# A three-stage transformer block on eight cores: layer 1 in two pairs of tiles, the second pair beside the first attention

## The diff under test

Layer 1 now runs for the pair C0, O0 and then for the pair O1, C1. An iteration takes two chunks for two tiles: 2 x 256 columns fill one PSUM bank, so there are twelve iterations for a pair, and 24 in all as before, but 512 columns wide on the other engines. C1's six units with their transposes are gone; only layer 2 has units, twelve of them. The second pair's iterations lie between the steps of the attention of O0. The up product has two PSUM slots instead of three, and the split hidden product two instead of three; two tiles share one accumulator bank; three banks are free for all else from the beginning. GpSimd makes the remainders of four weight chunks beside the first one (1, 2, 4, 7) where it had nine, and VectorE makes the other nineteen and that of the attention's weights, twenty in all, beside the projection's. The projection's weights have a place of their own and are loaded at once. Routing weights are made per pair. All step lists are new. The diff is cut to its core.

```diff
--- before.py
+++ after.py
-FRONT = (C0, O0, O1)
-FT = len(FRONT) * P
-UNITS = [(1, C1, j) for j in range(NJ)] + [(2, t, j) for t in OWN_TILES for j in range(NJ)]
+PAIRS = ((C0, O0), (O1, C1))
+FN = len(PAIRS[0])
+FT = FN * P
+PER = 2
+NB_P = CH // PER
+BLOCKS_1 = len(PAIRS) * NB_P
+UNITS = [(2, t, j) for t in OWN_TILES for j in range(NJ)]
 N_UNITS = len(UNITS)
 LAST_OF = {(layer, t): n for n, (layer, t, j) in enumerate(UNITS)}
 FIRST_OF = {(layer, t): n for n, (layer, t, j) in reversed(list(enumerate(UNITS)))}
 
-HURRIED = (LAST_OF[1, C1], N_UNITS - 1)
-U_SLOTS = 3
-H_SLOTS = 3
+U_SLOTS = 2
+H_SLOTS = 2
 
 
...
+PE_ORDER = [
...
+    ("warm", 17), ("warm", 19), ("logits", 0), ("warm", 18), ("warm", 20), ("warm", 23), ("G", 0), ("warm", 22), ("spread", 0), ("warm", 21),
+    ("warm", 24), ("warm", 26), ("warm", 25), ("U", 0), ("warm", 27), ("G", 1), ("U", 1), ("warm", 29), ("turn", "1", 2), ("warm", 28), ("G", 2),
+    ("U", 2), ("turn", "1", 3), ("G", 3), ("U", 3), ("G", 4), ("D", 0), ("G", 5), ("D", 1), ("U", 4), ("D", 2), ("D", 3), ("G", 6), ("logits", 1),
+    ("U", 5), ("U", 6), ("G", 7), ("D", 4), ("D", 5), ("G", 8), ("U", 7), ("U", 8), ("G", 9), ("D", 6), ("D", 7), ("G", 10), ("U", 9), ("D", 8),
+    ("U", 10), ("G", 11), ("spread", 1), ("D", 9), ("U", 11), ("G", 12), ("D", 10), ("D", 11), ("G", 13), ("U", 12), ("turn", "a", 0), ("G", 14),
+    ("U", 13), ("qkv", 0), ("turn", "a", 1), ("qkv", 1), ("U", 14), ("kt", 0), ("G", 15), ("qt", 1, 0, 0), ("kt", 1), ("D", 12), ("s", 1, 0),
...
+    ("G", 18), ("st", 1, 0, 1), ("s", 1, 13), ("av", 1, 0, 0), ("D", 15), ("s", 1, 14), ("st", 1, 1, 0), ("s", 1, 15), ("G", 19), ("st", 1, 1, 1),
+    ("D", 16), ("U", 18), ("qt", 1, 1, 1), ("U", 19), ("st", 1, 2, 0), ("av", 1, 0, 1), ("av", 1, 1, 0), ("st", 1, 2, 1), ("av", 1, 1, 1), ("G", 20),
+    ("st", 1, 3, 0), ("st", 1, 3, 1), ("av", 1, 2, 0), ("D", 17), ("G", 21), ("back", 1, 0), ("av", 1, 2, 1), ("av", 1, 3, 0), ("av", 1, 3, 1),
+    ("D", 18), ("back", 1, 1), ("U", 20), ("turn", "y", 1), ("G", 22), ("proj", 1), ("D", 19), ("U", 21), ("U", 22), ("G", 23), ("turn", "2", 1),
+    ("D", 20), ("U", 23), ("logit", "2", 1), ("begin gate", 0), ("D", 21), ("gate", 0), ("D", 22), ("D", 23), ("begin up", 0), ("begin gate", 1),
+    ("gate", 1), ("up", 0), ("turn", "a", 2), ("turn", "a", 3), ("qkv", 2), ("qkv", 3), ("hidden", 0), ("begin gate", 2), ("begin up", 1), ("up", 1),
...
+    ("av", 2, 2, 2), ("st", 2, 3, 1), ("hidden", 3), ("st", 2, 3, 2), ("av", 2, 2, 3), ("av", 2, 3, 0), ("begin up", 4), ("st", 2, 3, 3), ("up", 4),
+    ("av", 2, 3, 1), ("av", 2, 3, 2), ("av", 2, 3, 3), ("back", 2, 1), ("begin gate", 5), ("gate", 5), ("turn", "y", 2), ("begin down", 3),
+    ("proj", 2), ("begin up", 5), ("up", 5), ("hidden", 4), ("down", 3), ("turn", "2", 2), ("begin gate", 6), ("logit", "2", 2), ("gate", 6),
+    ("begin up", 6), ("hidden", 5), ("begin gate", 7), ("gate", 7), ("up", 6), ("begin down", 4), ("down", 4), ("begin gate", 8), ("hidden", 6),
+    ("begin up", 7), ("gate", 8), ("up", 7), ("begin down", 5), ("down", 5), ("begin up", 8), ("hidden", 7), ("begin gate", 9), ("up", 8),
+    ("gate", 9), ("begin down", 6), ("down", 6), ("begin up", 9), ("hidden", 8), ("begin gate", 10), ("gate", 10), ("up", 9), ("begin down", 7),
+    ("down", 7), ("begin gate", 11), ("begin up", 10), ("hidden", 9), ("up", 10), ("gate", 11), ("begin down", 8), ("begin up", 11), ("down", 8),
...
+DVE_ORDER = [
+    ("stats", "1", 0), ("stats", "1", 1), ("norm", "1", 0), ("norm", "1", 1), ("turn", "1", 0), ("turn", "1", 1), ("tops", 0), ("route", 0),
+    ("split lo", 3), ("gate it", 0), ("stats", "1", 2), ("stats", "1", 3), ("split lo", 5), ("norm", "1", 2), ("split lo", 6), ("norm", "1", 3),
+    ("up it", 0), ("gate it", 1), ("up it", 1), ("split lo", 8), ("gate it", 2), ("split lo", 9), ("turn", "1", 2), ("gate it", 3), ("split lo", 10),
+    ("turn", "1", 3), ("up it", 2), ("lo it", 0), ("lo it", 1), ("gate it", 4), ("split lo", 11), ("up it", 3), ("lo it", 2), ("split lo", 12),
+    ("split lo", 13), ("split lo", 14), ("up it", 4), ("lo it", 3), ("split lo", 15), ("gate it", 5), ("lo it", 4), ("split lo", 16),
+    ("split lo", 17), ("gate it", 6), ("up it", 5), ("up it", 6), ("lo it", 5), ("tops", 1), ("gate it", 7), ("lo it", 6), ("split lo", 18),
+    ("route", 1), ("split lo", 19), ("gate it", 8), ("up it", 7), ("lo it", 7), ("split lo", 20), ("gate it", 9), ("split lo", 21), ("up it", 8),
...
 POOL_ORDER = [
-    ("stats", "1", 0), ("stats", "1", 1), ("first lo", 0), ("stats", "1", 2), ("first lo", 1), ("pool lo", 1), ("pool lo", 2), ("pool lo", 3),
-    ("first lo", 2), ("gate it", 0), ("pool lo", 4), ("gate it", 1), ("gate it", 2), ("gate it", 3), ("gate it", 4), ("pool lo", 7), ("gate it", 5),
-    ("gate it", 6), ("pool lo", 10), ("stats", "1", 3), ("gate it", 7), ("gate it", 8), ("pool lo", 16), ("gate it", 9), ("gate it", 10),
-    ("gate it", 11), ("pool lo", 13), ("gate it", 12), ("gate it", 13), ("gate it", 14), ("gate it", 15), ("pool lo", 19), ("gate it", 16),
-    ("gate it", 17), ("gate it", 18), ("gate it", 19), ("gate it", 20), ("gate it", 21), ("gate it", 22), ("gate it", 23), ("weigh", 0),
-    ("stats", "a", 0), ("stats", "a", 1), ("weigh", 1), ("stats", "a", 2), ("weigh", 2), ("weigh", 3), ("weigh", 4), ("weigh", 5), ("stats", "2", 1),
-    ("weigh", 6), ("stats", "a", 3), ("weigh", 7), ("weigh", 8), ("weigh", 9), ("weigh", 10), ("weigh", 11), ("stats", "2", 2), ("weigh", 12),
-    ("weigh", 13), ("weigh", 14), ("weigh", 15), ("weigh", 16), ("weigh", 17),
+    ("stats", "1", 0), ("first lo", 0), ("stats", "1", 1), ("first lo", 1), ("first lo", 2), ("pool lo", 1), ("pool lo", 2), ("pool lo", 4),
+    ("stats", "1", 2), ("stats", "1", 3), ("pool lo", 7), ("gate it", 0), ("gate it", 1), ("gate it", 2), ("gate it", 3), ("gate it", 4),
+    ("gate it", 5), ("gate it", 6), ("gate it", 7), ("gate it", 8), ("gate it", 9), ("gate it", 10), ("gate it", 11), ("gate it", 12),
+    ("stats", "a", 0), ("gate it", 13), ("stats", "a", 1), ("gate it", 14), ("gate it", 15), ("gate it", 16), ("gate it", 17), ("gate it", 18),
+    ("gate it", 19), ("gate it", 20), ("gate it", 21), ("gate it", 22), ("stats", "2", 1), ("gate it", 23), ("weigh", 0), ("stats", "a", 2),
+    ("stats", "a", 3), ("weigh", 1), ("weigh", 2), ("weigh", 3), ("weigh", 4), ("weigh", 5), ("stats", "2", 2), ("weigh", 6), ("weigh", 7),
+    ("weigh", 8), ("weigh", 9), ("weigh", 10), ("weigh", 11),
 ]
...
-EARLY = 4
-
-ACC = {C0: 2, O0: 1, O1: 0, C1: 0}
-TENANT = {(1, C1): ("add", 1, O1), (2, O0): ("add", 1, O0), (2, O1): ("add", 1, C1)}
+EARLY = 2
+
+ACC = {t: n for n, tiles in enumerate(PAIRS) for t in tiles}
+TENANT = {(2, O0): ("add", 1, O0), (2, O1): ("add", 1, C1)}
...
-        bank = [ps(f"bank{b}") for b in range(BANKS - 1)] + [acc[ACC[C0]]]
-        u_slots = (u_ps, t_ps, bank[0])
+        acc = [ps(f"acc{b}") for b in range(len(PAIRS))]
+        bank = [ps(f"bank{b}") for b in range(BANKS)]
+        u_slots = (u_ps, t_ps)
...
+        def chunks_of(m):
+
+            return [PER * (m % NB_P) + n for n in range(PER)]
+
+        def tile_acc(layer, t):
+            return acc[ACC[t]][:, C * PAIRS[ACC[t]].index(t):][:, 0:C] if layer == 1 else acc[ACC[t]][:, 0:C]
...
-            sp.dma_start(X[:, FRONT[0], :], x[FRONT[0]]).then_inc(x_in[FRONT[0]], 16)
+            sp.dma_start(X[:, C0, :], x[C0]).then_inc(x_in[C0], 16)
             for n, arrived in enumerate(first_in):
                 sp.dma_start(w_in[:, 0, third(n)], w_chunks[0][:, third(n)]).then_inc(arrived, 16)
-                if n == 0:
-                    sp.dma_start(X[:, FRONT[2], :], x[FRONT[2]]).then_inc(x_in[FRONT[2]], 16)
-            for p in range(1, 4):
+            for p in range(1, 6):
                 load(p)
-            sp.dma_start(X[:, C1, :], x[C1]).then_inc(x_in[C1], 16)
-            for p in range(4, PROJ_PIECE):
+            for t in PAIRS[1]:
+                sp.dma_start(X[:, t, :], x[t]).then_inc(x_in[t], 16)
+            for p in range(6, N_PIECES):
...
+                elif name in ("G", "U"):
                     m, = at
-                    pe.wait_ge(*is_split(m))
-                    pe.wait_ge(gated, m)
-                    chunk(g_ps[:, 0:FT], m, 0, slice(0, FT)).then_inc(g_full, 1)
-                elif name == "U":
-                    m, = at
-                    if m - U_SLOTS < EARLY:
+                    part, dst, full = (0, g_ps, g_full) if name == "G" else (1, u_slots[m % U_SLOTS], u_full)
+                    if name == "G":
+                        pe.wait_ge(gated, m)
+                    elif m - U_SLOTS < EARLY:
                         wait(pe, glu_done, m - U_SLOTS + 1)
                     else:
                         pe.wait_ge(h_lo_done, m - U_SLOTS + 1)
-                    if m == 0:
+                    if name == "G" and m == NB_P:
+                        pe.wait_ge(xt_lo_done, max(WHOLE["turn", "1", t] for t in PAIRS[1]))
```

(175 more changed lines are left out.)

39 lines of the change are left out of this document (10 added, 29 removed), and 97 rows, old and new, of tables (ACT_ORDER, DVE_ORDER, PE_ORDER).

## The computation

```python
def ffn(x):                                   # E=32 experts, I=96, top 8
    p = softmax(x @ gate_w.T)
    vals, idx = top_k(p, 8)
    R = zeros.at[rows, idx].set(vals / vals.sum(-1, keepdims=True))
    g = einsum('th,eih->eti', x, Wg)
    u = einsum('th,eih->eti', x, Wu)
    out = einsum('eti,ehi->eth', silu(g) * u, Wd)
    return einsum('te,eth->th', R, out)

x = x + 0.5 * ffn(layernorm(x))
x = x + attn(layernorm(x))                    # 16 heads of 16, 4 key heads, rope, causal
x = x + 0.5 * ffn(layernorm(x))
```

## The kernel as it stood

| | us |
|---|---|
| median of 3 runs | 245.39 (245.13 to 257.06) |
| the profiled execution's own time | 244.33 |
| span of its slowest core | 242.5 (cores: 240.3 to 242.5) |
| PE busy | 221.7 (91%) |
| PEld busy | 185.2 (76%) |
| DVE busy | 162.6 (67%) |
| ACT busy | 110.1 (45%) |
| POOL busy | 83.7 (35%) |
| HBM read | 11.14 MB, most of it in the first 38 us |

### Profiler output for the unedited kernel

The page is one execution under the profiler, slowest core; times in us unless marked ns, Lnnn a source line. Parts: engine busy times, 40 slices in busy tenths (PEclk is TensorE's granted clock), DMA queues, the critical chain, the costliest instruction groups (busy, mean ns, idle before and its releaser), DMA issues.

```text
span 242.5 us, 3754 instructions; the slowest of 8 cores (240.3 to 242.5 us)
## 1 busy us (share of the span) xinstructions
PE 221.7 (91%) x1305; PEld 185.2 (76%) x1305; DVE 162.6 (67%) x396; ACT 110.1 (45%) x231; POOL 83.7 (35%) x76
## 2 busy tenths in 40 slices
PE   5999896999999999987799988989989988999995
PEld 1698796989999999865687657866757757778895
DVE  2347975857877856477889487668998776346352
ACT  3267643645544242127375951332379952232220
POOL 8276976477343533230022023131020113043220
PEclk9999999999999999999999999999999999999999
DMA  6999990000000000000010000000000000000001
GB/s 151 289 323 329 330 321 11 4 0 0 0 3 0 0 3 1 0 4 0 0 43 4 0 17 30 0 0 0 3 0 1 0 3 1 0 0 3 0 0 43
DMA packets 5618, 11.64 MB, mean 48 GB/s; under 512 B 736, under 2 KB 2400, under 8 KB 5600
## 3 DMA queue, kind: packets, MB, share of 16 engines
q1 hardware_dynamic: 5168, 11.14, 14.7%
q10 hardware_dynamic: 432, 0.26, 0.4%
HBM read 11.14 MB, written 0.26 MB: 47 GB/s over the span
## 4 chain that ended last, share of the span: by engine, by line
PE 66%; DVE 11%; ACT 9%; issue 5%; POOL 5%; DMA 1%; DVEq 1%; ACTq 0%
PE g_ps L441 3%; PE g_ps L453 3%; PE u_ps L441 3%; PE u_ps L443 3%; PE u_ps L442 3%; PE g_ps L455 3%; PE g_ps L454 3%; PE g_ps L443 3%; PE acc L524 3%; PE g_ps L442 3%; PE acc L471 3%; PE acc L473 3%; PE acc L472 3%; PE acc L526 2%; PE acc L525 2%
## 5 line engine op out<-in xcount | busy, mean ns | idle before, releaser
L1022 POOL TENSOR_TENSOR hid<-hid,R 128x512 f32<-128x512 f32 x18 | 24.4, 1354 | 100.0 <-DVE hid L824 85.3
L1014 POOL TENSOR_TENSOR hid<-hid,spread 128x384 f32<-128x384 f32 x20 | 25.0, 1251 | 27.6 <-DVE hid L806 27.6
L680 ACT ACTIVATE hid<-g_ps 128x384 f32<-128x384 f32 x24 | 11.8, 491 | 27.7 <-PE g_ps L455 25.0
L792 DVE TENSOR_TENSOR prob_lo<-prob,prob_hi 128x512 fp32r<-128x512 f32 x24 | 18.9, 801 | 7.4 <-ACT prob L776 7.1
L662 ACT ACTIVATE h_hi<-t_ps 128x512 fp32r<-128x512 f32 (+1 forms) x25 | 14.2, 566 | 18.5 <-PE t_ps L434 14.2
L524 PE MATMUL acc<-w_hi,h_hi 128*128 128x256 f32 x72 | 20.6, 286 | 0.9 <-DVE h_lo L792 0.9
L696 ACT ACTIVATE hid<-g_ps 128x512 f32<-128x512 f32 x18 | 10.8, 600 | 22.3 <-PE g_ps L443 16.4
L806 DVE SCALAR_TENSOR_TENSOR hid<-hid,g_ps 128x384 f32<-128x384 f32 x24 | 13.2, 550 | 11.1 <-ACT hid L680 10.9
L471 PE MATMUL acc<-w_hi,h_hi 128*128 128x256 f32 x72 | 20.6, 286 | 0.0
L792 DVE TENSOR_TENSOR h_lo<-t_ps,h_hi 128x512 fp32r<-128x512 f32 (+1 forms) x25 | 16.2, 649 | 6.4 <-ACT h_hi L662 6.3
L525 PE MATMUL acc<-w_lo,h_hi 128*128 128x256 f32 x72 | 20.1, 279 | 0.0
(11 more groups left out here) (208 smaller groups left out, 634.1 us busy)
## 6 DMA issues: line engine op xcount, KB each, us to landing
w_in<-in_w SPq DMA_DIRECT2D x23, 384.0 KB, 11.7
X<-in_x SPq DMA_DIRECT2D x3, 128.0 KB, 4.6
w_in<-in_w SPq DMA_DIRECT2D x3, 128.0 KB, 4.5
qkv_in<-in_qkv SPq DMA_DIRECT2D x1, 384.0 KB, 15.6
qkv_in<-in_proj SPq DMA_DIRECT2D x1, 256.0 KB, 3.0
mask<-in_mask SPq DMA_DIRECT2D x1, 256.0 KB, 2.6
out_y<-X SPq DMA_DIRECT2D x2, 128.0 KB, 1.7
X<-in_x ACTq DMA_DIRECT2D x1, 128.0 KB, 3.2
```

The source lines that it names most:

```text
L792: return v.tensor_tensor(dst, src, hi.bitcast(F32), ALU.subtract)
L1014: tt(h, h, spread, ALU.mult).then_inc(weighted, 1)
L1022: tt(h, h, R[:, t:t + 1, :].broadcast_to([P, IC, E]), ALU.mult).then_inc(weighted, 1)
```

## Timing with the edit

Run time went up by 3.7%.

The changed kernel took 253.95 us (median of four, 253.6 to 254.12) beside 245.26 us for the kernel before: ratio 1.0369, 95% interval 1.0321 to 1.0417. It is slower, outside the predicted range and on the other side.

What follows compares the result with a forecast made beforehand. TensorE was taken to bound the kernel from 20 to 150 us, VectorE close behind and pacing the first pair. The sum 245.4 - 2 (transposes) - 3 (idle time) = 240.4 gave 240.5 us, 8 times in 10 between 233 and 249.

Steps and rivals of the forecast that it cites:

- Matmuls of 256 columns cost about nothing more than wide ones, 0.12 us a step: Dense stretch: 256-column matmuls start 0.12 us apart, 384-column ones 0.17; 75 us for 24 chunks before, 52 for the first pair.
- VectorE sets the first pair's pace and it ends near 76 us: First pair: VectorE needs 56 us against TensorE's 52; attention 1 starts near 76 us instead of at 101.
- 4 us for VectorE over the whole pair: First pair: about 4 us lost because VectorE needs 56 us against TensorE's 52.
- The second pair gives about 3 us back in the holes of the first attention: Attention 1: 52 us of second-pair matmuls lie between its short steps; 3 of TensorE's 4.2 idle us come back.
- Leaving out the six units of C1 and their 24 transposes gives 2 us: Layer 1: the 24 transposes of C1's six units and their waits go, saving about 2 us.
- The sum: Whole kernel: 245.4 - 2 - 3 = 240.4 us, from dropped transposes and refilled idle time.
- The way to the other side was a slack VectorE, 249 us: First pair: VectorE works 87% of the time, 56 us become 64, TensorE stands 8 us longer; about 249 us.
- slower 0.20: Whole kernel: chance 0.20 of being slower by over 2%, beside 0.46 faster by over 2% and 0.34 within 2%.

## Looking back

### Why the prediction was wrong

**Main cause.** The slower time is the granted clock of TensorE on pairs of cores, not the new order of work. In the comparison that gave 253.95 us each execution had two to four cores with a mean clock of 0.872 to 0.881 and spans of 248.8 to 252.3 us, while the other cores of the same executions, with the same program, took 234 to 238 us at 0.986 to 1.000. In three later groups of runs, each on a chip of its own, the unedited changed kernel took 238.0 to 239.9 us in nine executions without such a pair, and 252.6 to 254.2 us in five with one (none of four, two of four and three of six by chip, where the comparison had four of four). The kernel before had its one disturbed execution, 257.06 us, in 29 (its clocks are not known), the changed kernel nine in 18.

**What sets the clock off.** With zeros as layer 1's tokens in its matmuls, all instructions and waits kept, no core was limited in ten executions on two chips where the real data gave five in ten, and the time was 238.6 to 239.8 us. So the values that layer 1 multiplies have a part in it, and the pattern of instructions alone did not bring it in ten executions. The numbers are small: if the values had no part, chance would still deal the five this way in 1.6 to 1.9% of cases. That it is the switching load of the array is the reading that fits; no run measured a load. The Trainium skill, "TensorE: Matmul & The Clock Gate", Part 1, describes a peak-current limiter with a third clock of 13/16 which zero operands don't trip: the 0.81 of the rows and the zeros here agree.

Where it begins is read in two traces. The changed kernel on core 4 of the comparison, where the limit holds from 20 to 180 us (windows):

```profile
12.00:16.00 4.00, 1.84 (x12) 1.43 (x14) 3.61 (x10) 1.96 (x5) 1.83 (x2) 1.00 1.01 335
16.00:20.00 4.00, 4.00 (x34) 3.91 (x33) 3.08 (x9) 2.68 (x5) 3.27 (x3) 0.99 1.02 310
20.00:24.00 4.00, 1.73 (x11) 1.12 (x10) 3.91 (x5) 1.50 (x3) 2.39 (x3) 0.78 0.97 285
```

The kernel before on the same core number:

```profile
12.00:16.00 4.00, 3.95 (x27) 3.67 (x28) 2.43 (x13) 2.08 (x6) 3.58 (x2) 1.00 0.98 256
16.00:20.00 4.00, 4.00 (x23) 3.15 (x22) 3.19 (x6) 3.21 (x6) 2.79 (x3) 1.00 1.04 372
20.00:24.00 4.00, 3.43 (x19) 2.56 (x18) 2.51 (x5) 2.80 (x5) 2.79 (x3) 1.00 1.00 315
```

Before, TensorE is busy without a break from 12 to 20 us and only a little less after. Changed, it stands for half of 12 to 16 us, runs 34 matmuls in a burst of 4 us, and stands again. Five of the eight cores have 33 to 36 matmuls in that window at a granted clock of 0.99 or 1.00; the other three are at 0.50 to 0.62 there, after the standstill, and have 15 to 19. Of the four pairs only cores 4 and 5 had both cores in the full burst, and only they were limited at its end. The same holds in the limited trace with VectorE's doubled remainders: the pairs 2 and 3, and 6 and 7, had both cores in the full burst and were limited from 20 us on, the other two pairs had one core each at the lower clock and were not. It is not enough, though: in the three traces of the unedited kernel without a limit, four pairs had both cores in the full burst and stayed at full clock after it. So that this burst, rather than the dense run from 40 us on, starts the limit fits all three pairs that were limited at 20 us, but is argued only. Nor is it the only way in: the other pair of the comparison's trace, cores 0 and 1, was limited from 87 us on, amid the second pair and the first attention. Doubling VectorE's remainders of the hidden product, which makes TensorE wait in the first pair from 34 us on, left three of six executions limited, one of them from 20 us on, before the edit acts. No run moved the burst itself, so which part of the new order is at fault stays open.

**Step by step.** The steps of the forecast, judged at a full clock:

- *Matmuls of 256 columns cost about nothing more than wide ones, 0.12 us a step.* Right at the full clock, 168 matmuls in 20 us. This is the step that failed in the comparison: it took the step of the kernel before for granted on every core. At 0.81 it was 0.13 us, 152 matmuls in 20 us.
- *VectorE sets the first pair's pace and it ends near 76 us.* The end was right, the reason only for the first 40 us. The first addition to X, which follows the pair's last down product, started at 77.0 us on the slowest core of an execution at a full clock, and at 73.6 us on a full-clock core of the comparison. But from 40 to 60 us TensorE was busy 20.0 of 20 us and VectorE 17.2: TensorE set the pace there, and the time lost lay earlier, at the standstills before 40 us. These did end with VectorE: on that full-clock slowest core TensorE waited 1.7 us for the normalised rows, 2.9 us for a gate step and 0.9 us for a hidden remainder, 5.5 us in all, where the forecast had 4 us for VectorE over the whole pair. On core 5 of the comparison, limited from 20 us on, it started at 82.5 us. Its whole span was 252.3 us against 234.2 us.
- *The second pair gives about 3 us back in the holes of the first attention.* TensorE was busy 19.89 of the 20 us from 100 to 120 us, against 15.78 before. The first attention now starts some 23 us earlier (first score matmul at 92.4 us, before at 115.3), and its own hole came along: TensorE was busy 8.39 of 10 us from 80 to 90 us. So an estimated 2 to 3 us came back.
- *Leaving out the six units of C1 and their 24 transposes gives 2 us.* Not measured alone. The sum was 5 us for all, and at a full clock 6.0 us came (245.0 to 239.0 us on one chip, ratio 0.9741, interval 0.9696 to 0.9785).
- *The way to the other side was a slack VectorE, 249 us.* It was not VectorE: in the comparison its busy time was 164.1 us, as at the full clock. The 253.95 us lie beyond even this worst case because a lower clock had no term in the sum. The forecast looked for the risk in waits and left out the clock, as all 40 slices before the change showed it full. It also gave slower 0.20, where nine of 18 executions of the changed kernel were 252.6 us or more.

### What to carry to other kernels

Look at every core's clock and span before looking for a wait: a slowest core with other cores of the same program 6% quicker is not slow by its order of work. A new order of matmuls on all eight cores can bring a lower clock in some executions, here nine of 18, even where it is quicker at the full clock; time it on more than one chip and give the rate of limited executions beside the median. To tell whether the data has a part, keep every instruction and multiply zeros, beside the kernel with real data on the same chip: where that one is not limited either, the zeros say nothing.

### What the runs showed of the hardware

- Between the two levels of 1.2 and 2.4 GHz there is a granted clock of 0.81. It went by pairs of neighbouring cores (0 and 1, 2 and 3, 4 and 5, 6 and 7), not by whole dies: cores 4 and 5 had it with 6 and 7 at 0.986 and 0.993 in the same execution. The Trainium skill, "TensorE: Matmul & The Clock Gate", Part 1, has the whole die limited together; these rows differ from it.
- Once there, it stayed for much the same time wherever it began, and not for as long as a load lasted. On core 4 it held from 19.8 to 179.9 us, through a standstill of TensorE and the drop to 0.50 at 24 to 30 us; on core 0 of the same execution it came at 86.8 and ended at 246.2 us. On all eight limited cores of the two traces that have any, the stretch from onset to release is 159.2 to 160.1 us, whatever TensorE did in it. That it can last longer is seen in the one execution with mean clocks of 0.813 to 0.823. Windows of core 4, then of core 0, around the releases:

```profile
178.00:180.00 2.00, 1.68 (x9) 1.07 (x8) 1.71 (x5) 0.05 (x1) 0.00 (x0) 0.82 0.00 0
180.00:182.00 2.00, 1.38 (x8) 0.68 (x6) 1.83 (x7) 0.33 (x1) 0.00 (x0) 1.00 0.00 0
```

```profile
84.00:86.00 2.00, 2.00 (x19) 2.00 (x19) 1.93 (x8) 1.11 (x5) 0.76 (x1) 1.00 0.01 4
86.00:88.00 2.00, 1.59 (x13) 1.42 (x12) 1.21 (x5) 1.41 (x6) 0.03 (x1) 0.89 0.04 8
...
244.00:246.00 2.00, 2.00 (x17) 1.98 (x16) 0.49 (x1) 0.00 (x0) 0.00 (x0) 0.81 0.00 0
246.00:248.00 2.00, 0.42 (x4) 0.21 (x2) 0.42 (x1) 0.00 (x0) 0.00 (x0) 0.98 0.12 40
```

- A granted clock of 0.81 did not lengthen the steps by a quarter: 152 matmuls in 20.00 busy us against 168 in 19.57 are 13% more time for each, and the spans of the limited cores in the comparison, 248.8 to 252.3 us, are 4 to 8% longer than the 233.6 to 238.4 us of the others.
- Apart from this, seven of the eight cores of the changed kernel fell to 0.50 (1.2 GHz) for 3.4 or 6.8 us between 15 and 31 us, during or after a standstill of TensorE at 12 to 16 or 20 to 24 us. It cost little: such cores, when not limited, still ended at 234 to 238 us. The standstills are the new order's own: in the kernel before TensorE was busy 3.95 of the 4 us from 12 to 16 us and 3.43 from 20 to 24 us on core 4, and no core fell.
